# Causal attention on one Trainium2 core: score tiles between the halves of the row masks, and mask matmuls on array tiles of 32 by 32

## What was changed

The mask matmuls become their own function. Each of the four bands of 32 queries is now on the array tile that has the head's 32 rows and the band's 32 columns, and writes only the band's 32 partitions; before, it was on all 128 columns, with zeros in the weights of the other bands. The products of a group are issued ahead of a score tile, and the masks behind it; in the second group of a quarter a further score tile stands between the two halves of the masks (in the third quarter, in the first group). The order of heads in the score tiles is changed so that neighbours use other rows of the array, and the groups take another order of pairs and query tiles. Which values are multiplied behind which tile stays as it was.

```diff
-TILE_ORDER = (0, 3, 2, 1)
-GROUP_PAIRS = (1, 0, 1, 1, 0, 1, 0, 0)
-GROUP_TILES = tuple(TILE_ORDER[GROUP_PAIRS[:g].count(GROUP_PAIRS[g])] for g in range(GROUPS))
+GROUP_PAIRS = (1, 0, 0, 1, 0, 1, 0, 1)
+GROUP_TILES = (0, 3, 0, 3, 1, 2, 2, 1)
+MASK_BLOCKS = tuple(range(P // HROWS))
...
-def row_scores(core, u, g, banks):
+def row_products(core, u, g, banks):
...
         nc.tensor.matmul(banks[:, k, 0:(i + 1) * P], core.q_stack[head_rows(j), c, b * S + i * P:b * S + (i + 1) * P],
-                         core.k_stack[head_rows(j), c, b * S:b * S + (i + 1) * P], start=True, stop=False,
-                         tile_position=(HROWS * j, 0))
-    for r in range(P // HROWS):
+                         core.k_stack[head_rows(j), c, b * S:b * S + (i + 1) * P], start=True, stop=True,
+                         tile_position=(HROWS * j, 0), skip_group_check=True)
+
+
+def row_mask(core, g, banks, blocks=MASK_BLOCKS):
+
+    nc = core.nc
+    pair, i = GROUP_PAIRS[g], GROUP_TILES[g]
+    for r in blocks:
         for k in range(2):
             j = 2 * pair + k
-            last = nc.tensor.matmul(banks[:, k, i * P + HROWS * r:(i + 1) * P], core.row_masks[head_rows(j), 0, r, :],
+            last = nc.tensor.matmul(banks[head_rows(r), k, i * P + HROWS * r:(i + 1) * P],
+                                    core.row_masks[head_rows(j), 0, r, head_rows(r)],
                                     core.row_masks[head_rows(j), 1, r, HROWS * r:P], start=False,
-                                    stop=(r == P // HROWS - 1), tile_position=(HROWS * j, 0))
+                                    stop=True, tile_position=(HROWS * j, HROWS * r), skip_group_check=True)
     return last
...
+    HEADS = (2, 0, 1, 3, 0, 1, 2, 3, 0, 1, 2, 3)
...
+    PARTS_BEHIND = {(0, 0): (1,), (0, 1): (2,), (1, 0): (3,), (1, 1): (4,)}
...
             def scores(u, k):
-                b, c, j = u // NC, u % NC, k % HPC
+                b, c, j = u // NC, u % NC, HEADS[k]
...
+            FIRST_HALF, SECOND_HALF = MASK_BLOCKS[:2], MASK_BLOCKS[2:]
             for u in range(UNITS + 1):
                 for quarter in range(QUARTERS):
                     groups, folded = early(u, quarter), u == UNITS - 1 and fold is not None
+                    two_first = bool(groups) and quarter == 2
                     if u < UNITS:
+                        if groups:
+                            rows(*groups[0])
                         scores(u, 3 * quarter)
-                        if groups:
-                            maxima(*groups[0])
+                        if two_first:
+                            mask(*groups[0], FIRST_HALF)
+                            scores(u, 3 * quarter + 1)
+                            mask(*groups[0], SECOND_HALF)
+                        elif groups:
+                            mask(*groups[0])
                         if quarter == 3 and u + 1 < UNITS:
                             turn_maxima(u + 1)
...
                     if u < UNITS:
-                        scores(u, 3 * quarter + 1)
+                        if groups:
+                            rows(*groups[1])
+                        if not two_first:
+                            scores(u, 3 * quarter + 1)
+                        if groups and not two_first:
+                            mask(*groups[1], FIRST_HALF)
...
-                        if len(groups) == 2:
-                            maxima(*groups[1])
                         if folded and quarter == 2:
                             fold.fold_keys(pe)
                         scores(u, 3 * quarter + 2)
+                        if groups:
+                            mask(*groups[1], MASK_BLOCKS if two_first else SECOND_HALF)
```

More of the change, by code:

```diff
@@ L1021, in row_scores @@
         nc.tensor.matmul(banks[:, k, 0:(i + 1) * P], core.q_stack[head_rows(j), c, b * S + i * P:b * S + (i + 1) * P],
-                         core.k_stack[head_rows(j), c, b * S:b * S + (i + 1) * P], start=True, stop=False,
-                         tile_position=(HROWS * j, 0))
-    for r in range(P // HROWS):
+                         core.k_stack[head_rows(j), c, b * S:b * S + (i + 1) * P], start=True, stop=True,
[4 more added lines that the diff above has]
+    for r in blocks:
         for k in range(2):
             j = 2 * pair + k
-            last = nc.tensor.matmul(banks[:, k, i * P + HROWS * r:(i + 1) * P], core.row_masks[head_rows(j), 0, r, :],
+            last = nc.tensor.matmul(banks[head_rows(r), k, i * P + HROWS * r:(i + 1) * P],
+                                    core.row_masks[head_rows(j), 0, r, head_rows(r)],
                                     core.row_masks[head_rows(j), 1, r, HROWS * r:P], start=False,
-                                    stop=(r == P // HROWS - 1), tile_position=(HROWS * j, 0))
+                                    stop=True, tile_position=(HROWS * j, HROWS * r), skip_group_check=True)
     return last
+def row_scores(core, u, g, banks):
+    row_products(core, u, g, banks)
+    return row_mask(core, g, banks)
 def row_maxima(core, u, g, banks):
@@ L1314, in emptied, with rows @@
                     pe.wait_ge(*exp_ready.at(before - min((before + 1) // (TILES + 1), UNITS - 1)))
-            def maxima(u, g):
+            def rows(u, g):
                 n = group(u, g)
@@ L1326, in maxima, with mask @@
                     pe.wait_ge(*max_ready.at(n - 1))
-                row_scores(core, u, g, row_banks(n)).then_inc(*rows_ready.up(1))
+                row_products(core, u, g, row_banks(n))
+            def mask(u, g, blocks=MASK_BLOCKS):
+                last = row_mask(core, g, row_banks(group(u, g)), blocks)
+                if blocks[-1] == MASK_BLOCKS[-1]:
+                    last.then_inc(*rows_ready.up(1))
+            def maxima(u, g):
+                rows(u, g)
+                mask(u, g)
             def join_maxima(u):
@@ L1385, in _ @@
                     groups, folded = early(u, quarter), u == UNITS - 1 and fold is not None
+                    two_first = bool(groups) and quarter == 2
                     if u < UNITS:
+                        if groups:
+                            rows(*groups[0])
                         scores(u, 3 * quarter)
-                        if groups:
-                            maxima(*groups[0])
+                        if two_first:
[4 more added lines that the diff above has]
+                            mask(*groups[0])
                         if quarter == 3 and u + 1 < UNITS:
                             turn_maxima(u + 1)
-                    if u >= 1 and quarter < 2:
-                        values(u - 1, 1 + 2 * quarter)
+                    if u >= 1:
+                        for part in PARTS_BEHIND.get((quarter, 0), ()):
+                            values(u - 1, part)
                     if u < UNITS:
-                        scores(u, 3 * quarter + 1)
+                        if groups:
[4 more added lines that the diff above has]
+                            mask(*groups[1], FIRST_HALF)
                         if route is not None and u == UNITS - 1 and quarter == 0:
@@ L1406, in _ @@
                             fold.fold_values(pe)
-                    if u < UNITS:
-                        if len(groups) == 2:
-                            maxima(*groups[1])
                         if folded and quarter == 2:
@@ L1412, in _ @@
                         scores(u, 3 * quarter + 2)
+                        if groups:
+                            mask(*groups[1], MASK_BLOCKS if two_first else SECOND_HALF)
                     if u >= 1 and quarter == 2 and u < UNITS:
                         turn_raw(pe, u - 1)
-                    if u >= 1 and quarter < 2:
-                        values(u - 1, 2 + 2 * quarter)
+                    if u >= 1:
+                        for part in PARTS_BEHIND.get((quarter, 1), ()):
+                            values(u - 1, part)
                     if u < UNITS and quarter == 3:
@@ L1460, in _ @@
                     act.wait_ge(*scores_ready.at(n + 1))
-                    nc.scalar.activation(core.head_probs[:, (u % 2) * HPC + k % HPC, at:at + w],
+                    nc.scalar.activation(core.head_probs[:, (u % 2) * HPC + HEADS[k], at:at + w],
                                          ring_bank(place_of_tile(n))[:, 0:w], ACT.Exp, scale=float(HD) ** -0.5).then_inc(*exp_ready.up(1))
```

## The program it belongs to

```python
# layer 0, dense path (q, k, v: 2 x 16 x 512 x 8)
scores = jnp.einsum('bqhd,bkhd->bhqk', q, k) / np.sqrt(hd).astype(np.float32)
causal = jnp.tril(jnp.ones((s, s), bool))
scores = jnp.where(causal, scores, jnp.finfo(scores.dtype).min)
attn = jax.nn.softmax(scores, axis=-1)
o = jnp.einsum('bhqk,bkhd->bqhd', attn, v).reshape(b, s, d)
...
# layer 2, four times
o = merge_heads(sdpa(q, k, v, causal_bias)) @ Wo[l].T + bo[l]
```

## The kernel as it stood

| | |
|---|---|
| time, median of 3 runs | 1420.2 us (1420.09 to 1420.42) |
| profiled execution | 1421.64 us, span 1419.9 us, mean granted clock 0.979 |
| TensorE matmul busy | 1302.7 us (92%), 10821 instructions |
| VectorE busy | 894.0 us (63%) |
| ScalarE busy | 719.5 us (51%) |
| mask matmuls (L1027) | 2560, from 76.2 to 924.1 us |
| score tiles' matmuls (L1356) | 640 |
| from 442 to 463 us, in the middle of one call | TensorE 20.73 us busy of 21, VectorE 17.43, ScalarE 16.96, clock 1.00 |

### One profiled run, no edit

The page is one execution under the profiler, slowest core; times in us unless marked ns, Lnnn a source line. Parts: engine busy times, 40 slices in busy tenths (PEclk is TensorE's granted clock), DMA queues, the critical chain, the costliest instruction groups (busy, mean ns, idle before and its releaser), DMA issues. The chain is left out here.

```text
span 1419.9 us, 27146 instructions
## 1 busy us (share of the span) xinstructions
PE 1302.7 (92%) x10821; PEld 798.2 (56%) x10823; DVE 894.0 (63%) x2232; ACT 719.5 (51%) x1572; POOL 173.7 (12%) x223
## 2 busy tenths in 40 slices
PE   5799898889999989998899899999889999998998
PEld 5445464556544555455544554556337777776776
DVE  4668476754578666776577747864654777775343
ACT  1468433222258655775478446854343666664121
POOL 1203110200003220322023201321000000000000
PEclk9999799999999999999999999999996999999999
DMA  3200000200000000000000000001103000000000
GB/s 121 80 11 3 1 1 1 89 22 0 1 23 3 2 21 1 24 2 1 21 24 3 1 22 24 3 1 48 62 0 122 1 1 1 1 1 1 1 1 15
DMA packets 5452, 26.98 MB, mean 19 GB/s; under 512 B 656, under 2 KB 3024, under 8 KB 4560
## 3 DMA queue, kind: packets, MB, share of 16 engines
q1 hardware_dynamic: 5328, 25.26, 4.9%
HBM read 24.73 MB, written 0.52 MB: 18 GB/s over the span
## 5 line engine op out<-in xcount | busy, mean ns | idle before, releaser
L1037 DVE TENSOR_REDUCE minus_max<-ps 128x2 f16<-128x1024 f32 (+2 forms) x320 | 252.5, 826 | 70.9 <-PE ps L1027 70.6
L1461 ACT ACTIVATE scratch<-ps 128x512 f32<-128x512 f32 (+1 forms) x480 | 232.1, 536 | 67.8 <-PE ps L1356 61.8
L1435 POOL TENSOR_SCALAR_AFFINE_SELECT scratch<-scratch 128x512 f32<-128x512 f32 x160 | 100.5, 640 | 561.1 <-ACT scratch L1461 561.1
L1356 PE MATMUL ps<-stacks 32*128 32x512 f16 (+3 forms) x640 | 143.3, 304 | 0.0
L1720 PEld LDWEIGHTS ps<-weights,hidden 128*128 128x128 f32 x1088 | 127.0, 192 | 16.7 <-issue 16.7
L1370 PE MATMUL ps<-scratch,stacks 128*32 128x256 f32 (+2 forms) x1600 | 127.9, 400 | 5.3 <-DVE hidden L1293 5.3
L1720 PE MATMUL ps<-weights,hidden 128*128 128x128 f32 x1088 | 127.1, 275 | 0.0
L1021 PE MATMUL ps<-stacks 32*128 32x128 f16 (+3 forms) x640 | 98.5, 305 | 5.0 <-DVE scratch L1182 4.1
L1356 PEld LDWEIGHTS ps<-stacks 32*128 32x128 f16 x640 | 45.0, 92 | 101.9 <-ACT scratch L1461 48.7
L1799 DVE TENSOR_TENSOR hidden<-hidden,ps 128x512 f32<-128x512 f32 x72 | 49.3, 687 | 79.4 <-ACT hidden L1766 79.1
L1027 PEld LDWEIGHTS ps<-row_masks 32*128 32x128 bf16 x2560 | 90.1, 93 | 16.0
(11 more groups left out here) (322 smaller groups left out, 2369.4 us busy)
## 6 DMA issues: line engine op xcount, KB each, us to landing
weights<-in_l3f SPq DMA_DIRECT2D x1, 4184.0 KB, 13.3
weights<-in_l1f SPq DMA_DIRECT2D x1, 3076.0 KB, 10.4
weights<-in_l2b SPq DMA_DIRECT2D x4, 768.5 KB, 4.2
weights<-in_l2a SPq DMA_DIRECT2D x4, 707.5 KB, 4.1
weights<-in_l0f SPq DMA_DIRECT2D x1, 2756.0 KB, 9.1
weights<-in_l3x SPq DMA_DIRECT2D x1, 2126.0 KB, 7.8
weights<-in_l0x SPq DMA_DIRECT2D x1, 2114.0 KB, 10.7
weights<-in_l2f SPq DMA_DIRECT2D x1, 1616.5 KB, 7.0
```

What stands on the lines that cost most here:

```text
L1037: return core.nc.vector.tensor_reduce(core.minus_max[:, u % 2, i, first:first + HROWS + 1:HROWS], banks[:, :, 0:(i + 1) * P], AX.X, ALU.ma ...
L1356: last = nc.tensor.matmul(ring_bank(place_of_tile(n))[:, col:col + w], core.k_stack[head_rows(j), c, b * S + kt * P:b * S + (kt + 1) * P], ...
L1435: nc.gpsimd.affine_select(diagonal, diagonal, pattern=[[0, HPC], [1, P]], compare_op=ALU.is_ge, fill=0.0, base=0, channel_multiplier=-1).t ...
L1461: nc.scalar.activation(core.head_probs[:, (u % 2) * HPC + k % HPC, at:at + w], ring_bank(place_of_tile(n))[:, 0:w], ACT.Exp, scale=float(H ...
```

## Forecast, written ahead of the run

No engine alone was taken to bound the attention. Per unit, 2.2 us of shape changes less 1.4 us of loads is 0.8 us; idle time absorbs two thirds, leaving 0.3 us, times 40 is 12 us: 1432 us, between 1396 and 1462 us.

## Timing with the edit

The edit cost 20.0% of the run time.

The kernel takes 1705.4 us (median of 4 runs, 1698.2 to 1708.0) against 1420.1 us before: a ratio of 1.200, 95% interval 1.196 to 1.204. The change costs 285 us. The mean granted clock of TensorE falls from 0.979 to 0.813.

The account below looks back on a forecast made before the run.

Parts of the forecast that it names:

- The one other outcome that it named: Attention: shape changes cost next to nothing, waits shorten by some 0.6 us a unit, about 1396 us; faster given 0.37.
- Its smaller terms: TensorE in an attention unit: 2.2 us added by changes of tile shape, 1.4 us saved on mask loads.
- slower: Whole kernel: the change makes it slower, forecast 1432 us, chance 0.56.
- the 12 ways in from score tile to masks: TensorE in an attention unit: each mask block behind a score tile costs 0.15 us more.
- the ways back from masks to other work: TensorE in an attention unit: some eight returns from masks to another tile shape cost 0.05 us more each.
- the mask loads: TensorE in an attention unit: 64 loads take 2.9 us; side by side on narrower tiles, half, 1.4 us, is saved.
- two thirds of the net cost: Attention: idle time on VectorE and TensorE absorbs about this share of 0.8 us a unit, so 0.3 us stays.
- the more even reductions: VectorE in the attention: groups come in more even sizes, helping shorten waits in the faster case; no separate size given.

## Afterwards

### Why the prediction was wrong

**Main cause.** TensorE's granted clock fell to the lower of its two levels (0.50, 1.2 GHz) in the five attention calls: it was there for 597 of their 642 us, against 17 of 360 us before. By the estimate below this accounts for about three quarters of the 285 us. Two runs show it. With every value matmul issued twice and nothing else altered, the clock came back to 1.00 in most of the attention. A unit (one batch entry and 4 heads; 40 in all) went from 15.26 to 11.88 us, and the kernel from 1705.4 to 1616.2 us, though it did more. With each block of masks in one piece, not in two halves around a score tile, the clock came back part of the way through a call, and the same unit took 12.71 us at 0.50 and 8.09 us at 1.00.

**What made the clock fall.** Two parts of the change did it together. Call masks on tiles of 32 by 32 narrow and those on 32 by 128, as before, wide. With the new order and wide masks the mean clock was 0.970 and the kernel took 1434.8 us; with the old order and narrow masks it was 0.980 and 1450.8 us; with both it is 0.813 and 1705.4 us. With the new order and masks on the whole array, and the same waits between score tiles and masks, it was 0.982 and 1543.7 us.

**The two parts of the loss, worked out.** The new order with wide masks has units of 7.61 us. Narrow masks add 2.12 us at full clock (two runs with doubled values, one with narrow and one with wide masks, 11.88 less 9.76). So the changed kernel would have units of about 9.73 us at full clock, 1.85 us above the 7.88 us of before, or 74 us in 40 units. The measured unit is 15.26 us; the other 5.53 us, 221 us in 40 units, are the clock. The sum of 295 us is near the 285 us measured. It takes both costs as additive, which is an approximation. Another way gives the same: 15.26 us times 8.09 over 12.71, the two clocks of one unit in the run with undivided blocks, is 9.71 us.

**Which step failed.** The prediction was 1432 us, with a range up to 1462 us. It had no term for the clock at all, and gave no reason for leaving it out: every stall was priced at the speed seen before. The term that it left out is the largest one, about 221 us. The one other outcome that it named was a faster one. Its smaller terms were too small as well: by the estimate above the kernel would have taken about 1494 us even at full clock, still above the range.

**Direction and mechanism of the smaller part were right.** It said that masks of another tile shape would have to wait behind the score tile, and that this would outweigh the cheaper loads. With the old order and narrow masks alone the kernel took 1450.8 us at a clock of 0.980, and the trace of the changed kernel has the masks' load 0.31 us behind the score tile's, with 0.23 us of it idle. That "slower" came true by so much is not to its credit: most of it came from the clock.

**Its terms were mis-sized too.** All of these are at full clock, from the two runs with doubled values, narrow against wide masks, in us a unit. It counted 1.8 for the 12 ways in from score tile to masks; they cost 2.64 (3.43 against 0.79), 0.22 each in place of 0.15. It counted 0.4 for the ways back from masks to other work; they cost 0.39, so this term was right. It took 1.4 off for the mask loads; the steps within the blocks of masks shrank by 0.85 (from 1.02 to 0.17). The net is 2.12, not 0.8. The split between ways in and loads is rough, as with wide masks part of the wait for the tile ahead falls inside the block.

**The idle time absorbed nothing that can be seen.** It let idle time take up two thirds of the net cost, TensorE's 1.2 us a unit among it, which the profile puts down to ScalarE. But most of that idle time stands behind value matmuls, and has the same length whichever releaser is named. In the kernel before:

```profile
451.10 0.09 PEld L1356 LDWEIGHTS ps<-stacks 32*128 32x128 f16 x1 [0.41 <-ACT stacks L1448]
452.14 0.09 PEld L1356 LDWEIGHTS ps<-stacks 32*128 32x128 f16 x1 [0.41 <-issue]
455.41 0.11 PEld L1356 LDWEIGHTS ps<-stacks 32*128 32x128 f16 x2 [0.41 <-ACT scratch L1461]
```

From the last load of values to the next load, five times a unit, it was 2.6 us a unit in all at full clock, in the kernel before and in the runs with narrow masks, and 4.8 us in the changed kernel at half clock. Time that grows with TensorE's clock period is most likely its own streaming, not a wait for ScalarE, and there was nothing in it to absorb a stall.

**The new order helped inside a unit.** With the new order and wide masks a unit fell from 7.88 to 7.61 us, but that run took 1434.8 us, 0.9% more than before, with clock dips in the first units of the last three calls. No run separates the more even reductions from the rest of the order. The faster outcome that it named, 0.6 us a unit gained, needed changes of shape that cost next to nothing, and the ways in cost 2.64 us.

**What was first believed of the clock, and fell.** That the waits themselves lower it: refuted by the masks on the whole array with the same waits. That narrow masks alone lower it: refuted by the old order with all masks narrow, which kept 0.980. That more work of any kind would raise it: with each score matmul twice, on a quarter of the array's rows, it stayed at 0.50 and the kernel took 1861.6 us. What agrees with most runs is that the clock depends on how much of the whole array works, and not only on whether TensorE works; that is not shown. The Trainium skill, "TensorE: Matmul & The Clock Gate", Part 1, says that the gate is set by how busy TensorE has recently been. The profile's busy share does not tell the two levels apart here: it was 15.26 of 15.26 us in a unit at 0.50, and 7.75 of 7.88 us in one at 1.00.

**Left open.** The new order with undivided blocks of narrow masks does the work of a unit in 8.09 us at full clock, faster than the old order with narrow masks (8.78 us), yet it loses the clock in the first unit of a call (1511.8 us, mean clock 0.920) and the old order doesn't. Both have 8 blocks of masks a unit. The share of the array at work over a whole unit can't explain that; something in the first unit may, where no values are multiplied yet and spin matmuls, which only keep TensorE at work, stand between score tiles. No run isolated it. Why the clock came back in that run after 17 to 55 us, and never within a call of the changed kernel, is open too. The price of narrow masks was also not measured at full clock in the changed kernel itself, but with doubled values in both arms.

### What to carry to other kernels

Narrow array tiles made the mask loads cheaper here, but only among neighbours of the same shape: each way from a score tile into a block of narrow masks cost 0.22 us more than into wide ones at full clock, and the steps between the block's loads gave back 0.07 us. So put work of one shape together and count the changes. Read an idle time at more than one place, and at more than one clock if there is one, before counting on it to absorb a stall. Before moving work to smaller tiles on a stretch where TensorE is nearly always busy, give the clock a term or a rival of its own: it cost about 5.5 us a unit here, more than the instructions and their waits (1.85 us). And the first thing to read in the new profile is the granted clock, not the groups.

### What the runs showed of the hardware that was not expected

- The profile's busy share of TensorE does not tell the level of the clock: 15.26 us busy of 15.26 at a clock of 0.50, against 7.75 of 7.88 at 1.00.
- The same unit can run at either level of the clock. With the new order and undivided narrow masks, units of 12.71 us at 0.50 were followed by units of 8.09 us at 1.00 in the same call. With the changed kernel the clock stayed low for the whole call (0.50 from 96 to 220 us), with doubled values it was back by 120 us.
- Work that changes no result can pay: doubling the value matmuls, which use all rows and columns, took 89 us off; doubling the score matmuls, which use 32 rows, added 156 us.
- A unit of the same program took 8.09 us at full clock and 12.71 us at half, a factor of 1.57 and not 2. Not every step stretches: from a score tile's load to its masks' it was about 0.31 us at full clock and 0.53 us at half, while a block of eight narrow mask loads took 0.11 and 0.12 us.
